# Linear attention with gated experts on 8 cores: x loaded in longer rows, gating stage and engine orders rearranged

**Trace summary.** The page is one execution under the profiler, slowest core; times in us unless marked ns, Lnnn a source line. Parts: engine busy times, 40 slices in busy tenths (PEclk is TensorE's granted clock), DMA queues, the critical chain, the costliest instruction groups (busy, mean ns, idle before and its releaser), DMA issues.

```text
span 58.5 us, 1883 instructions; the slowest of 8 cores (57.5 to 58.5 us)
## 1 busy us (share of the span) xinstructions
PE 51.5 (88%) x748; PEld 38.2 (65%) x748; DVE 40.8 (70%) x124; ACT 35.4 (60%) x85; POOL 43.7 (75%) x50
## 2 busy tenths in 40 slices
PE   3993999999989699999999899999946999999930
PEld 3973576368556554888864356568734799999920
DVE  1919994896990056899778958879969973508930
ACT  1705067679899997845608868896933996730000
POOL 6942996999127999999999998939893999492000
PEclk9999999999999999999999999999999999999998
DMA  0487899993343374236799996000000000000023
GB/s 0 129 139 130 238 290 284 315 374 127 106 141 91 71 109 58 41 53 143 230 234 227 205 234 126 0 0 0 17 0 0 0 11 0 0 0 11 0 68 111
DMA packets 6057, 6.31 MB, mean 108 GB/s; under 512 B 2448, under 2 KB 4112, under 8 KB 6048
## 3 DMA queue, kind: packets, MB, share of 16 engines
q1 hardware_dynamic: 5904, 6.08, 42.7%
q10 hardware_dynamic: 144, 0.10, 0.5%
HBM read 5.33 MB, written 0.59 MB: 101 GB/s over the span
## 4 chain that ended last, share of the span: by engine, by line
PE 34%; POOL 31%; issue 11%; DVE 8%; DMA 6%; ACT 4%; POOLq 0%
POOL acc_s L404 18%; PE out_ps L1308 7%; DMA x<-x_in 6%; POOL acc_s L411 5%; PE g_ps L1318 3%; POOL qk_parts L422 3%; POOL w_lo L394 3%; DVE qkv L913 3%; PE g_ps L1106 2%; PE g_ps L1079 2%; PE g_ps L1080 2%; PE y_ps L1079 2%; PE g_ps L1081 2%; PE y_ps L1081 2%; PE y_ps L1294 2%
## 5 line engine op out<-in xcount | busy, mean ns | idle before, releaser
L404 POOL TENSOR_TENSOR acc_s<-acc_s,y_tmp 128x384 f32<-128x384 f32 x13 | 13.3, 1021 | 2.9 <-ACT y_tmp L587 2.4
L587 ACT ACTIVATE y_tmp<-y_ps,rw 128x192 f32<-128x192 f32 x26 | 9.4, 418 | 3.3 <-PE y_ps L1081 3.3
L892 DVE SCALAR_TENSOR_TENSOR acc_v<-y_ps,rw,acc_v 128x192 f32<-128x192 f32 x22 | 7.9, 405 | 4.7 <-PE y_ps L1081 4.7
L1079 PE MATMUL y_ps<-w_hi,xt_hi 128*128 128x384 f16 x32 | 10.5, 328 | 0.8 <-POOL w_lo L394 0.5
L1081 PE MATMUL y_ps<-w_hi,xt_lo 128*128 128x384 f16 x32 | 10.4, 326 | 0.0
L1080 PE MATMUL y_ps<-w_lo,xt_hi 128*128 128x384 f16 x32 | 10.4, 326 | 0.0
L437 POOL TENSOR_TENSOR mixed_lo<-mixed,mixed_hi 128x512 f16<-128x512 f32 x6 | 6.9, 1160 | 0.8 <-ACT mixed_hi L612 0.8
L394 POOL TENSOR_TENSOR w_lo<-stage,w_hi 128x768 f16<-128x768 f32 x4 | 6.5, 1643 | 0.9 <-ACT w_hi L531 0.9
L1091 PE MATMUL y_ps<-warm_bf 128*32 128x128 bf16 x48 | 5.6, 312 | 0.9 <-POOL warm_bf L361 0.9
L1091 PEld LDWEIGHTS y_ps<-warm_bf 128*32 128x32 bf16 x48 | 4.9, 145 | 1.1 <-POOL warm_bf L361 0.9
L1079 PEld LDWEIGHTS y_ps<-w_hi,xt_hi 128*128 128x128 f16 x32 | 3.1, 98 | 3.8 <-DVE acc_v L892 1.1
(11 more groups left out here) (167 smaller groups left out, 128.7 us busy)
## 6 DMA issues: line engine op xcount, KB each, us to landing
rw_spread<-rw_rows SPq DMA_DIRECT2D x4, 512.0 KB, 10.7
stage<-w_in SPq DMA_DIRECT2D x4, 384.0 KB, 8.4
out_pack<-out_pack_in SPq DMA_DIRECT2D x1, 722.0 KB, 10.5
v_rows<-v_ones SPq DMA_DIRECT2D x1, 288.0 KB, 2.4
v_blocks<-v_rows SPq DMA_DIRECT2D x4, 72.0 KB, 3.5
x<-x_in SPq DMA_DIRECT2D x2, 128.0 KB, 3.6
lin_pack<-lin_pack_in SPq DMA_DIRECT2D x1, 256.0 KB, 5.5
q_groups<-q_t SPq DMA_DIRECT2D x4, 64.0 KB, 2.0
```

Source lines behind the costliest of these rows:

```text
L404: g.tensor_tensor(acc_s[:, i, :, :], acc_s[:, i, :, :], y_tmp[:, count % TMP, :, :], ALU.add)\
L587: a_.activation(dst, bank[:, u * W3:(u + 1) * W3], ACT.Copy, scale=rw[:, i, 2 * p + u:2 * p + u + 1]).then_inc(y_read["S"], 1)
L892: v.scalar_tensor_tensor(out=acc_v[:, i, u, :], in0=y, scalar=weight_of, in1=acc_v[:, i, u, :], op0=ALU.mult, op1=ALU.add)\
L1079: t_.matmul(dst, lh, rh, start=True, stop=False)
```

**Starting point.**

| | before |
|---|---|
| time, median of 3 runs | 61.51 us (60.38 to 61.8) |
| the profiled execution's own time | 60.26 us |
| its span, first to last instruction, slowest core | 58.5 us (cores 57.5 to 58.5) |
| TensorE (PE) busy | 51.5 us, 88% |
| GpSimd (POOL) busy | 43.7 us, 75% |
| VectorE (DVE) busy | 40.8 us, 70% |
| ScalarE (ACT) busy | 35.4 us, 60% |
| chain that ended last, by engine | PE 34%, POOL 31%, issue 11%, DVE 8%, DMA 6%, ACT 4% |
| of it, the line of the y_add of GpSimd | 18% (13 adds, mean 1021 ns) |
| x, two loads, from issue to landing | median 3.6 us |
| mixed_lo on GpSimd | 6 of mean 1160 ns |
| mixed_hi on ScalarE | 6 of mean 626 ns |

**Computes.**

```python
def _gating(hidden_states, sim_matrix, gates):
    logits = _normalize(flat, -1) @ _normalize(sim_matrix, 0) - jax.nn.sigmoid(gates)
    gated = jax.nn.relu(logits)
    mask = _ste(gated)
    inactive = jnp.sum(mask, axis=1) == 0
    _, fb_idx = jax.lax.top_k(logits, MIN_EXPERTS)      # 2 of 16
    ...
    masked_logits = jnp.where(mask > 0, gated, -jnp.inf)
    return jax.nn.softmax(masked_logits, axis=-1)

# linear attention: 16 heads of width 8, causal, token by token
q = jax.nn.elu(x @ Wq + bq) + 1.0;  k = jax.nn.elu(x @ Wk + bk) + 1.0;  v = x @ Wv + bv
s = s + k_i v_i^T;  z = z + k_i
values_i = (q_i s) / (q_i z + 1e-06);  return values @ Wo + bo

# experts: HEAD_DIM 64
rw = _gating(hidden_states, sim_matrix, gates)
q, k, v = (einsum('bte,bted->btd', rw, einsum('btc,ecd->bted', hidden_states, w)) for w in (q_proj, k_proj, v_proj))
attn = softmax(causal(q k^T / sqrt(64))) v
ffn = einsum('bted,edc->btc', attn[:, :, None, :] * rw[..., None], o_proj)

xn = _layernorm(x)
return x + linear_attention(xn) + ffn(xn)
```

**Modification.** x comes from memory laid out by partition, so that each half is one row of 1,024 bytes in each partition where it was two of 512. On GpSimd the power for the deviations of tiles 2 and 3 comes ahead of the one for the experts' norms. On VectorE find_idle comes ahead of gate_argument. Around this the order of nearly every list is new: among others w3_high(3) and w3_low(3) come ahead of the first y_scale and y_add, elu_exp(0) and elu(0) come ahead of gate_exp and routing_weights, states and linear_scores move back behind more y blocks, eo_low behind y_join(1), mixed_low(0, 0) behind qk_low(3), and residual() to the end of GpSimd's list. The operations and their shapes are the same.

```diff
--- before.py
+++ after.py
@@ -21,10 +21,10 @@
 
 
 def build(nc, x_in, gate_in, lin_in, w3_in, out_in, out):
-    _, T, D = x_in.shape
+    _, NT, D = x_in.shape
+    T = NT * x_in.shape[0]
     _, E, W3 = w3_in.shape
     HD = W3 // 3
-    NT = T // P
     C = 32
     CT = P // C
     NC = T // C
@@ -310,7 +310,7 @@
         def _(sp):
             for n in range(2):
                 tiles = slice(n * NT // 2, (n + 1) * NT // 2)
-                sp.dma_start(x[:, tiles, :], x_in[0].rearrange("(i p) d -> p i d", p=P)[:, tiles, :])\
+                sp.dma_start(x[:, tiles, :], x_in[:, tiles, :])\
                   .then_inc(x_loaded[n], 16)
             sp.dma_start(lin_pack[:, :], lin_in).then_inc(lin_loaded, 16)
             for n in range(W3_PARTS):
@@ -461,46 +461,46 @@
 
 
             inverse_deviation(0)
+            inverse_deviation(1)
             sim_inverse()
-            inverse_deviation(1)
             length_inverse()
             lin_low()
             w3_low(0)
             w3_low(1)
             w3_low(2)
+            w3_low(3)
             y_add(0, 0)
-            w3_low(3)
             y_add(0, 1)
             y_add(0, 2)
             y_add(0, 3)
+            y_add(1, 0)
             y_join(0)
-            y_add(1, 0)
+            y_add(1, 1)
+            y_add(1, 2)
+            chain_carry(2)
+            y_join(1)
             eo_low()
-            y_add(1, 1)
-            chain_carry(2)
-            y_add(1, 2)
+            y_add(2, 0)
             chain_carry(3)
-            y_join(1)
             qk_low(0)
             add_carries()
-            y_add(2, 0)
+            y_add(2, 1)
             qk_low(1)
-            y_add(2, 1)
             y_add(2, 2)
             y_join(2)
             y_add(3, 0)
+            y_add(3, 1)
             qk_low(2)
-            y_add(3, 1)
             y_add(3, 2)
             last_sum_s()
+            qk_low(3)
             mixed_low(0, 0)
-            qk_low(3)
             mixed_low(0, 1)
-            residual()
             mixed_low(1, 0)
             mixed_low(1, 1)
             mixed_low(2, 0)
             mixed_low(2, 1)
+            residual()
 
         @block.scalar
         def _(act):
@@ -632,35 +632,35 @@
             xt_high(1)
             w3_high(0)
             w3_high(1)
+            elu_exp(0)
             gate_exp()
+            elu_relu(0)
             w3_high(2)
-            elu_exp(0)
-            elu_relu(0)
             elu_exp(1)
             elu_relu(1)
+            w3_high(3)
             y_scale(0, 1)
+            y_scale(0, 2)
             keep_weights()
-            y_scale(0, 2)
-            k_tokens()
-            w3_high(3)
-            place_k(0)
             y_scale(0, 4)
             y_scale(0, 5)
+            y_scale(0, 7)
+            cast_future()
+            y_scale(1, 1)
+            y_scale(1, 3)
+            k_tokens()
+            place_k(0)
+            y_scale(1, 5)
+            y_scale(1, 7)
+            eo_high()
             place_k(1)
             place_k(2)
-            y_scale(0, 7)
-            y_scale(1, 1)
-            y_scale(1, 3)
-            cast_future()
-            eo_high()
-            y_scale(1, 5)
-            y_scale(1, 7)
             qk_high(0)
             y_scale(2, 1)
             y_scale(2, 3)
             y_scale(2, 5)
+            keep_qk(0)
             qk_high(1)
-            keep_qk(0)
             y_scale(2, 7)
             y_scale(3, 1)
             soft_exp(0)
@@ -671,21 +671,21 @@
             qk_high(2)
             y_scale(3, 6)
             soft_exp(1)
+            mixed_high(0, 0)
             keep_qk(2)
-            mixed_high(0, 0)
             probs_out(1)
-            mixed_high(0, 1)
             qk_high(3)
             soft_exp(2)
+            mixed_high(0, 1)
             keep_qk(3)
+            probs_out(2)
             mixed_high(1, 0)
             mixed_high(1, 1)
-            probs_out(2)
             soft_exp(3)
             keep_values()
             mixed_high(2, 0)
+            mixed_high(2, 1)
             probs_out(3)
-            mixed_high(2, 1)
 
         @block.vector
         def _(dve):
@@ -981,57 +981,57 @@
             guard_variance(0)
             token_stats(2)
             token_stats(3)
-            sim_guard()
             mean_variance(2)
             mean_variance(3)
             guard_variance(1)
-            sigmoid_sum()
+            sim_guard()
+            variance_inverse()
             normalise(0)
             normalise(1)
+            length_squared()
+            normalise(2)
+            length_guard()
+            normalise(3)
             sim_diagonal()
-            variance_inverse()
-            length_squared()
-            length_guard()
-            normalise(2)
-            normalise(3)
-            sigmoid_inverse()
+            sigmoid_sum()
             xt_low(0)
             sim_scale()
             sim_high()
             xt_low(1)
             sim_low()
+            sigmoid_inverse()
             scale_cosines()
             gate_logits()
             find_largest()
+            find_idle()
             gate_argument()
-            find_idle()
             choose_two()
             mark_two()
             weigh()
             total_weight()
             invert_total()
+            elu(0)
             routing_weights()
+            y_add(0, 0)
+            elu(1)
             values()
-            y_add(0, 0)
-            elu(0)
-            elu(1)
+            y_add(0, 3)
             place_k(3)
-            y_add(0, 3)
             y_add(0, 6)
             y_add(1, 0)
             y_add(1, 2)
             y_add(1, 4)
+            y_add(1, 6)
             mask_states(0)
             y_finish(0)
             mask_states(1)
+            y_add(2, 0)
+            y_add(2, 2)
             mask_scores(0)
             mask_scores(1)
-            y_add(1, 6)
+            y_finish(1)
             mask_scores(2)
             mask_scores(3)
-            y_add(2, 0)
-            y_add(2, 2)
-            y_finish(1)
             y_add(2, 4)
             y_add(2, 6)
             y_add(3, 0)
@@ -1042,22 +1042,22 @@
             row_max(1)
             mix(0, 0)
             mix(0, 1)
-            la_guard(0)
-            la_inverse(0)
             y_add(3, 7)
             last_sum_v()
             y_finish(3)
-            la_values(0)
+            la_guard(0)
             row_max(2)
-            la_guard(1)
-            la_inverse(1)
             mix(1, 0)
             mix(1, 1)
+            la_inverse(0)
+            la_guard(1)
+            invert_sums(0, 3)
+            la_inverse(1)
+            la_values(0)
             la_values(1)
             row_max(3)
-            invert_sums(0, 3)
+            mix(2, 0)
             invert_sums(3, 4)
-            mix(2, 0)
             mix(2, 1)
             mix(3, 0)
             mix(3, 1)
@@ -1326,24 +1326,22 @@
             warm(10)
             x_transpose(0)
             x_transpose(1)
-            sim_spread()
             x_transpose(2)
             x_transpose(3)
+            sim_spread()
             warm(8)
             gate_logits()
             project(0)
             project(1)
             project(2)
             y(0, 0)
-            weights_transpose()
             y(0, 1)
             y(0, 2)
             y(0, 3)
+            weights_transpose()
+            y(0, 4)
             k_to_tokens()
-            y(0, 4)
             y(0, 5)
-            states(0)
-            states(1)
             y(0, 6)
             y(0, 7)
             y(1, 0)
@@ -1351,22 +1349,23 @@
             y(1, 2)
             y(1, 3)
             y(1, 4)
-            linear_scores(0)
-            linear_scores(1)
             y(1, 5)
             y(1, 6)
-            linear_scores(2)
             y(1, 7)
-            linear_scores(3)
-            la_before(0)
+            states(0)
+            states(1)
             y(2, 0)
             y(2, 1)
             y(2, 2)
+            linear_scores(0)
+            linear_scores(1)
             y(2, 3)
+            linear_scores(2)
+            linear_scores(3)
             y(2, 4)
             y(2, 5)
+            y(2, 6)
             qk_transpose(0)
-            y(2, 6)
             y(2, 7)
             y(3, 0)
             y(3, 1)
@@ -1378,30 +1377,31 @@
             qk_transpose(1)
             y(3, 5)
             y(3, 6)
+            attend(0)
+            soft_scores(1)
             y(3, 7)
-            soft_scores(1)
-            attend(0)
+            la_before(0)
             la_within(0)
             la_before(1)
+            la_before(2)
+            qk_transpose(2)
+            probs_transpose(1)
             la_within(1)
-            qk_transpose(2)
-            la_before(2)
-            probs_transpose(1)
             soft_scores(2)
+            attend(1)
             la_within(2)
             la_before(3)
             la_within(3)
-            attend(1)
             qk_transpose(3)
+            probs_transpose(2)
             add_pairs(0, 0)
```

(10 more changed lines are left out.)

**Forecast.** GpSimd was taken to bound the middle from about 18 to 45 us, TensorE the rest. The terms -0.2 - 1.4 - 0.4 + 0.3 = -1.7 us gave 59.8 or 58.6, stated as 59.5 us, range 57.7 to 61.2.

**Outcome.** Run time went down by 3.8%.

The changed kernel takes 58.58 us, median of 4 runs, against 61.12 us for the kernel before in the same comparison (4 runs). The ratio is 0.962, with a 95% interval of 0.9544 to 0.9696: about 2.3 us less.

The account below looks back on a forecast made before the run.

Parts of the forecast that it names:

- gating: Gating stage: earlier normalising of tiles 2 and 3 and longer x rows, mostly given back before the first reader; counted 0.2 us.
- the part of w3 earlier: Middle: w3_high(3) straight behind the elu parts, one add moved behind it, so GpSimd's whole queue is 1.4 us ahead.
- an idle of GpSimd in tile 3: Middle, GpSimd's list in tile 3: an idle of 0.9 us before qk_low(2), from which 0.4 us was to be gained.
- tail: From qk_transpose(3) to the last output: mixed_low(0, 0) no longer fills a wait, so TensorE stands perhaps 0.3 us for it.
- the 0.4 us from the reordered powers: Gating: second rstd power starts near 6.25 instead of 6.75, so tiles 2 and 3 are normalised and transposed 0.4 us earlier.
- Middle: GpSimd's queue 1.4 us ahead by the early w3, another 0.4 us from tile 3; last_s near 40.4 instead of 42.17.
- The tail shifts as a whole: From qk_transpose(3) at 45.42 to the last output at 56.08 TensorE is full, so this stretch only moves.
- The strongest way to a loss: First blocks: ScalarE's longer list frees banks late, TensorE starves, states and scores pile up before the tail: 61.9 us.

**Why the time fell, and where the prediction was right and wrong.**

The prediction was 59.5 us with a range of 57.7 to 61.2; measured were 58.58 us, 0.962 of the time before (0.9544 to 0.9696).

**The main cause.** GpSimd no longer holds TensorE back. Before, the last of its low halves, qk_low(3), started at 44.4 us and released at 45.0 TensorE's transposes of q and k for the softmax of the last tile, qk_transpose(3) (means of the cores). After, qk_low(3) starts at 41.2, TensorE comes to these transposes at 42.6 by its own list, and the 10.7 us behind them are unchanged. Two things made it, each tried without the other. The new middle is above all the last part of w3 split before the first add, and y(0, 6) and the nine blocks behind it placed ahead of the linear attention's states. With it, the new first stage and the old tail, the last output came 1.28 us earlier, ratio 0.986 (0.977 to 0.996). The new order of the tail without the new middle gave 0.78 us, ratio 0.987 (0.984 to 0.991). Everything together gives 2.43 us. Of the middle, the early w3 was taken out of the changed kernel alone and took 1.73 us with it; the move of the states and the smaller moves were not tried by themselves.

**Where the sum was off.** The prediction added -0.2 us (gating), -1.4 (the part of w3 earlier), -0.4 (an idle of GpSimd in tile 3) and +0.3 (tail), -1.7 in all. Between the same points the two traces show -1.76 us at GpSimd's last join, where gating and w3 together had -1.6; another -0.60 from there to the last sum, where the idle had -0.4; and -0.07 from the last sum to the last output, where the tail had +0.3. These make the measured -2.43. All three errors go the same way, and the range was wide enough to hold them. Some luck is in the 59.5: it was put between 59.8 (61.51 less 1.7) and 58.6 (60.26 less 1.7) with no working for the choice, and it came nearer to the measured 58.58 than the first of these.

**Gating, right in what gives the gain back.** The prediction said that most of the 0.4 us from the reordered powers would be given back, because the exponential of the gate waits behind elu_exp(0) and the routing weights behind elu(0). gate_logits started 0.22 us earlier and the routing weights were made 0.68 us later. With the longer rows of x and the new first stage alone the kernel took 61.02 us, ratio 1.001 (0.995 to 1.008). There is no sign of the 0.2 us that the sum still counted, though so little would be lost in that interval. The prediction had the gating stage on the chain, by its slowest core; on the other seven the chain of the kernel before starts with the load of w3.

**Middle, right in direction, too small, and one condition missing.** The prediction had w_lo of the last part start near 16.2 us, 2.4 us earlier, and GpSimd's queue 1.4 us ahead by it; w_lo started at 14.6 (mean), 3.6 us earlier. What the argument did not see is that the early w3 is worth nothing by itself. With only the two calls moved in the kernel before, w_lo started at 15.95 instead of 18.2, and y(0, 6) still at 20.2: the cast of 0.86 us pushed back the first y_scale and k_tok, and states, which stood ahead of y(0, 6), with them. Only with states moved back does w_lo set the pace. In the changed kernel with w3 late, y(0, 6) waited 1.8 us for w_lo on core 0, and 1.73 of the 2.43 us were lost. The prediction named states only as something that might pile up.

**Tail, wrong in sign.** It was counted as +0.3 us, because mixed_low(0, 0) comes only behind qk_low(3) where it had filled a wait. It had not only filled a wait: it ran beside VectorE's y_finish(3), on the chain. GpSimd and VectorE of the kernel before, on its slowest core:

```profile
42.78 1.15 POOL L437 TENSOR_TENSOR mixed_lo<-mixed,mixed_hi 128x512 f16<-128x512 f32 x1
...
42.85 1.49 DVE L913 TENSOR_TENSOR qkv<-last_v,last_s 128x384 f32<-128x384 f32 x1 [0.49 <-POOL last_s L416]
```

and of the changed kernel:

```profile
40.23 0.56 DVE L913 TENSOR_TENSOR qkv<-last_v,last_s 128x384 f32<-128x384 f32 x1 [0.48 <-POOL last_s L416]
...
41.31 0.55 POOL L422 TENSOR_TENSOR qk_parts<-qkv,qk_parts 128x192 f16<-128x192 f32 x1 [1.11 <-ACT qk_parts L593]
41.82 1.17 POOL L437 TENSOR_TENSOR mixed_lo<-mixed,mixed_hi 128x512 f16<-128x512 f32 x1
```

The same addition takes 0.56 us alone and 1.49 us when GpSimd started 0.07 us ahead of it. All eight cores of both kernels show 1.49 to 1.50 and 0.56. Putting mixed_low(0, 0) back ahead of qk_low(3), with two other moves of GpSimd's list, brought 1.50 us back. What counts is when GpSimd ends. With all four lists of the tail put back in the changed kernel, the addition started 0.15 to 0.36 us behind GpSimd's instruction on five cores, as on core 3:

```profile
40.95 1.27 POOL L437 TENSOR_TENSOR mixed_lo<-mixed,mixed_hi 128x512 f16<-128x512 f32 x1
...
41.31 1.33 DVE L913 TENSOR_TENSOR qkv<-last_v,last_s 128x384 f32<-128x384 f32 x1
```

There it took 1.42 or 1.33 us. In all five kernels in which the two meet, on every core, it ends 0.40 to 0.43 us behind GpSimd's instruction; in the four in which they do not, it takes 0.56 us on every core. Three earlier additions of the same line in the changed kernel (core 2), each started beside GpSimd, take 1.14, 1.00 and 1.13 us and also end 0.41 to 0.42 us behind it, so this price is still paid there. The page "SBUF — State Buffer" of the Trainium skill, section "Who interferes with whom", says that a VectorE instruction with two inputs in SBUF contends with a GpSimd instruction that reads SBUF, that the port pair they share is an exclusive lock, and that issue order decides who blocks; the trace agrees, with VectorE second and GpSimd's 1.15 us no longer than the 1.16 and 1.17 us of its instructions of this kind elsewhere. The 0.3 us that TensorE was to lose at add_pairs(0, 0) did not come: no wait for mixed_low stands ahead of it in the changed kernel, in which probs_transpose(2) comes first.

**The tail shifts as a whole, right.** The prediction had TensorE full from the last tile's transposes on. From qk_transpose(3) to the last output it was 10.66 us before and 10.65 after.

**What limits the kernel now.** The 0.9 us won at y_finish(3) is mostly hidden. qk_low(3) moved by 3.22 us, TensorE's transposes behind it only by 2.41: TensorE's own list has become the limit there. With TensorE's old order put back behind la_within(0), all else as changed, qk_low(3) stayed where it was (41.4) and the transposes started at 43.4, and the kernel took 59.8 us, ratio 0.989 (0.981 to 0.997). With GpSimd's list of the tail put back it took 60.73 us, no faster than the kernel before, but that is a core whose clock fell in the tail: the mean last output was still 1.0 us earlier than before. With all four lists of the tail put back it took 59.68 us. By the median core's last output the three cost 1.6, 1.2 and 1.2 us, so the gain of the tail belongs to no single list.

**The strongest way to a loss** was that ScalarE's longer list would starve TensorE in the first blocks. TensorE did wait there in the changed kernel, 0.46 us for w_lo and 0.87 us for VectorE's first reading on core 2. But nothing piled up: from y(0, 6) to the last block no core has a wait of TensorE of 0.2 us or more.

Open: the first stage was undone only by building it on the kernel before, not by taking it out of the changed kernel; there the chain of four cores starts with the load of x (6 to 7% of it), so it may be worth more than it was before. Moving mixed_low(0, 0) alone was not tried, nor states alone.

**What to carry to other kernels.**

A call that releases an engine earlier is worth only what the next call in that engine's list can use; move the two together, and try each alone to see which pays. When lists of several engines were ordered together, half of one order with half of another can be worse than either, so a single list undone measures the mismatch as well as its own worth. Before filling a wait of GpSimd, look at what VectorE runs in that moment: here a filler of 1.15 us cost 0.93 us on the chain. And look at what limits next: with the filler gone, TensorE's own list hid most of these 0.93 us.

**What the runs showed of the hardware.**

**TensorE's clock and the place of a wait.** On some cores the granted clock is 0.50, that is 1.2 GHz instead of 2.4, for some microseconds between 8 and 15 us, in all these kernels; which cores, changes from run to run. With w3 early in the kernel before, core 7 (stretches in us, then busy time of TensorE, its weight loads, VectorE, ScalarE and GpSimd, granted clock, DMA share, GB/s):

```profile
6.00:8.00 2.00, 1.36 (x12) 0.84 (x9) 1.89 (x13) 0.34 (x2) 1.87 (x4) 0.97 0.84 221
8.00:10.00 2.00, 1.69 (x10) 1.13 (x10) 1.67 (x8) 1.43 (x4) 1.82 (x2) 0.50 1.00 287
10.00:12.00 2.00, 1.98 (x16) 0.91 (x17) 1.32 (x9) 1.21 (x4) 1.78 (x2) 0.50 1.11 325
12.00:14.00 2.00, 2.00 (x14) 1.43 (x13) 1.58 (x13) 2.00 (x5) 2.00 (x2) 0.50 0.72 281
14.00:16.00 2.00, 2.00 (x15) 1.30 (x13) 1.57 (x4) 1.83 (x3) 1.15 (x2) 0.82 0.06 19
```

Before the fall TensorE had been busy 1.36 of 2 us. This core ended at 59.9 us where the others had 57.0 to 58.7, and the time is that of the slowest core: so this kernel can be 1.0 us worse while its mean last output moved by 0.17. How busy TensorE was in these stretches does not by itself tell which core falls: in the kernel before it was busy 1.71 us of 6 to 8 us and 1.54 of 8 to 10 us on core 2, and 1.68 and 1.54 us on core 4; core 2 kept the full clock, core 4 fell to half by 10 us. With GpSimd's old list in the changed tail, core 7 shows a second such stretch:

```profile
43.00:44.00 1.00, 0.42 (x18) 0.23 (x5) 1.00 (x3) 0.80 (x4) 0.55 (x1) 1.00 0.00 0
44.00:45.00 1.00, 0.64 (x6) 0.45 (x5) 1.00 (x6) 0.79 (x2) 0.51 (x1) 0.90 0.00 0
45.00:46.00 1.00, 1.00 (x11) 1.00 (x10) 0.68 (x3) 0.81 (x2) 1.00 (x2) 0.50 0.00 0
46.00:47.00 1.00, 1.00 (x7) 0.53 (x5) 0.00 (x0) 0.71 (x2) 1.00 (x2) 0.50 0.06 16
47.00:48.00 1.00, 1.00 (x6) 0.92 (x5) 0.57 (x1) 0.00 (x0) 1.00 (x2) 0.50 0.00 0
48.00:49.00 1.00, 1.00 (x12) 0.99 (x11) 0.13 (x2) 0.85 (x3) 1.00 (x1) 0.89 0.00 0
```

TensorE was busy 0.42 and 0.64 of a microsecond in the two before it; the stretch behind was full of work and ran at half speed. This core's last output came at 56.47 us, the other seven had 54.1 to 54.9. Core 4 of the same run waited 1.22 us for GpSimd at 42.9 us, was busy 0.12 and 0.64 us of the two microseconds from 42 on, and kept the full clock, so a fall there is a risk of such waits and no certainty: where it comes, it costs about 2 us. The Trainium skill, "TensorE: Matmul & The Clock Gate", section "What's actually happening", has a clock gate that a monitor sets by how busy TensorE has been recently; the rows shown agree in that each fall follows a stretch with waits, and cores 2 and 4 above show that the busy share of such a stretch alone does not decide it.

**A wait of TensorE that nothing releases.** Ahead of some of the small matmuls of the linear attention (32 columns, some 10 ns apart) TensorE stands 0.2 to 1.5 us with "issue" as the reason, in all these kernels, though not on every core. In the changed kernel, core 2, twice:

```profile
39.47 0.32 PE L1220 MATMUL g_ps<-past_state,q_groups 128*32 128x36 f32 x11 [0.81 <-issue]
...
43.39 0.42 PE L1231 MATMUL g_ps<-v_blocks,scores 128*32 128x36 f32 x25 [0.81 <-issue]
```

Before, the wait for GpSimd hid it; after, it is 1.6 us of this core's way to qk_transpose(3), and differs between cores (none of such length on core 6, which ended its last output at 52.70, core 2 at 54.32). Its cause was not tried.
